# Layer norm, attention and a mixture of experts in one kernel: statistics of the input by bn_stats and bn_aggr, three of four parts normalized on GpSimd

### What does this kernel compute?

```python
def _layernorm(x, axis=-1, eps=1e-05):
    m = jnp.mean(x, axis=axis, keepdims=True)
    v = jnp.var(x, axis=axis, keepdims=True)
    return (x - m) / jnp.sqrt(v + eps)
...
# attention: 16 heads of 64, x is (4, 1024, 128) float32
scores = jnp.einsum('nbsd,nbSd->nbsS', K, Q) / jnp.sqrt(jnp.float32(d))
scores = jnp.triu(scores)
scores = jnp.where(scores == 0, jnp.finfo(jnp.float32).min, scores)
attn = jax.nn.softmax(scores, axis=-1)
inp_down = jnp.einsum('bse,ned->nbsd', inputs, WV_down)
v_down = jnp.einsum('nbss,nbsd->nbsd', attn, inp_down)
V = jnp.einsum('nbsd,nde->nbse', v_down, WV_up)
delta_e = jnp.mean(V, axis=0)
return inputs + delta_e
...
x = L0_attn_inputs
xn = _layernorm(x, axis=-1)
s = _L0_attn_ref(xn, L0_attn_WQ, L0_attn_WK, L0_attn_WV_down, L0_attn_WV_up)
g = _silu(_L0_ffn_ref(xn, ...))      # 16 experts, top 2 of each token
x = x + s * g
```

### What does the change do?

VectorE takes the mean and the variance of each tile by `bn_stats` and `bn_aggr` (16 instructions for a part of eight tiles) in place of two sums over the whole part, a subtraction over the whole part, and ScalarE's square. ScalarE still takes the root; four small VectorE instructions (there were six) correct it and give its inverse. The first part is normalized by eight VectorE instructions, one for a tile, and PE turns a tile as soon as it is there; the other three parts are normalized by GpSimd, also tile by tile. ScalarE's list at the start has a new order. In the diff, lines that only rename semaphores are left out.

```diff
 # GpSimd, after its constants
+            for c in range(1, 4):
+                pool.wait_ge(root_ready, c + 1)
+                for t in range(PART * c, PART * (c + 1)):
+                    nc.gpsimd.tensor_scalar(xn[:, t, :], x_sb[:, t, :], mean_var[:, t, 0:1], stat[:, 3, t:t + 1],
+                                            ALU.subtract, ALU.mult).then_inc(xn_ready, 1)
...
 # ScalarE
             def root(c):
                 t = slice(PART * c, PART * (c + 1))
-                act.wait_ge(var_ready, c + 1)
-                nc.scalar.activation(stat[:, 3, t], stat[:, 2, t], ACT.Sqrt, bias=eps_t[:, :], scale=1.0 / EMB).then_inc(std_ready, 1)
+                act.wait_ge(var_ready, PART * (c + 1))
+                nc.scalar.activation(stat[:, 0, t], mean_var[:, t, 1], ACT.Sqrt, bias=eps_t[:, :], scale=1.0).then_inc(std_ready, 1)
...
-            square(0)
             root(0)
-            square(1)
+            root(1)
+            root(2)
             copy_first_xnT()
-            root(1)
-            square(2)
+            root(3)
             copy_first(0)
             copy_first(1)
-            root(2)
-            square(3)
-            root(3)
...
 # PE
             pe.wait_ge(consts, 2)
-            pe.wait_ge(xn_ready, 1)
             for t in range(PART):
+                pe.wait_ge(xn_ready, t + 1)
                 ins = nc.tensor.transpose(ps[:, 4 * BANK + t * P:4 * BANK + (t + 1) * P], xn[:, t, :], ident[:, :])
...
                 elif kind == "N":
-                    pe.wait_ge(xn_ready, idx + 1)
+                    pe.wait_ge(xn_ready, PART * (idx + 1))
...
 # VectorE
-            def centre(c):
-                t = slice(PART * c, PART * (c + 1))
+            def statistics(c):
                 dve.wait_ge(x_in[c], 16)
-                step(nc.vector.tensor_reduce(stat[:, 0, t], x_sb[:, t, :], axis=AXIS_X, op=ALU.add))
-                step(nc.vector.tensor_scalar(stat[:, 1, t], stat[:, 0, t], 1.0 / EMB, None, ALU.mult))
-                nc.vector.tensor_tensor(xn[:, t, :], x_sb[:, t, :], per_token(1, c), ALU.subtract).then_inc(centred, 1)
-            def sum_squares(c):
-                dve.wait_ge(squared, c + 1)
-                nc.vector.tensor_reduce(stat[:, 2, PART * c:PART * (c + 1)], sq[:, c % 2], axis=AXIS_X, op=ALU.add).then_inc(var_ready, 1)
-            def normalize(c):
+                for t in range(PART * c, PART * (c + 1)):
+                    nc.vector.bn_stats(parts[:, t % PART, :], x_sb[:, t, :]).then_inc(stats_in, 1)
+                dve.wait_ge(stats_in, PART * (c + 1))
+                for t in range(PART * c, PART * (c + 1)):
+                    ins = nc.vector.bn_aggr(mean_var[:, t, :], parts[:, t % PART, :])
+                    ins.then_inc(var_ready, 1)
+            def roots(c):
                 t = slice(PART * c, PART * (c + 1))
                 dve.wait_ge(std_ready, c + 1)
-                step(nc.vector.reciprocal(stat[:, 4, t], stat[:, 3, t]))
...
-                nc.vector.tensor_tensor(xn[:, t, :], xn[:, t, :], per_token(4, c), ALU.mult).then_inc(xn_ready, 1)
+                step(nc.vector.reciprocal(stat[:, 1, t], stat[:, 0, t]))
+                step(nc.vector.scalar_tensor_tensor(out=stat[:, 2, t], in0=mean_var[:, t, 1], scalar=EPS, in1=stat[:, 1, t], op0=ALU.add, op1=ALU.mult))
+                step(nc.vector.scalar_tensor_tensor(out=stat[:, 2, t], in0=stat[:, 2, t], scalar=-0.5, in1=stat[:, 1, t], op0=ALU.mult, op1=ALU.mult))
+                nc.vector.scalar_tensor_tensor(out=stat[:, 3, t], in0=stat[:, 2, t], scalar=1.5, in1=stat[:, 1, t],
+                                               op0=ALU.add, op1=ALU.mult).then_inc(root_ready, 1)
-            centre(0)
-            centre(1)
-            sum_squares(0)
-            normalize(0)
-            sum_squares(1)
-            centre(2)
-            normalize(1)
-            sum_squares(2)
-            centre(3)
-            normalize(2)
-            sum_squares(3)
-            normalize(3)
+            statistics(0)
+            roots(0)
+            dve.wait_ge(root_ready, 1)
+            for t in range(PART):
+                nc.vector.tensor_scalar(xn[:, t, :], x_sb[:, t, :], mean_var[:, t, 0:1], stat[:, 3, t:t + 1], ALU.subtract, ALU.mult).then_inc(xn_ready, 1)
+            for c in range(1, 4):
+                statistics(c)
+                roots(c)
```

More of the change, by code:

```diff
@@ L177, in program @@
         wk_sb = sb("wk_sb", [P, PAIRS, P])
-        stat = sb("stat", [P, 6, TILES])
+        stat = sb("stat", [P, 4, TILES])
+        parts = sb("parts", [P, PART, 6])
+        mean_var = sb("mean_var", [P, TILES, 2])
         eps_t = sb("eps_t", [P, 1])
@@ L204, in program @@
         final_buf = sb("final_buf", [P, 3, FINAL, EMB])
-        sq = pair_buf[:, :, :].rearrange("p a (t e) -> p a t e", e=EMB)
         vs = pair_buf
@@ L228, in program @@
         dve_step, pool_step, chain_step = sem("dve_step"), sem("pool_step"), sem("chain_step")
-        centred, squared, var_ready, std_ready = sem("centred"), sem("squared"), sem("var_ready"), sem("std_ready")
+        stats_in, var_ready, std_ready, root_ready = sem("stats_in"), sem("var_ready"), sem("std_ready"), sem("root_ready")
         xn_ready, xnT_ps, xnT_ready = sem("xn_ready"), sem("xnT_ps"), sem("xnT_ready")
@@ L801, in step @@
                 dve.wait_ge(dve_step, steps[0])
-            def per_token(row, c):
-                return stat[:, row, PART * c:PART * (c + 1)].unsqueeze(2).to_broadcast([P, PART, EMB])
-            def centre(c):
-                t = slice(PART * c, PART * (c + 1))
+            def statistics(c):
                 dve.wait_ge(x_in[c], 16)
-                step(nc.vector.tensor_reduce(stat[:, 0, t], x_sb[:, t, :], axis=AXIS_X, op=ALU.add))
-                step(nc.vector.tensor_scalar(stat[:, 1, t], stat[:, 0, t], 1.0 / EMB, None, ALU.mult))
-                nc.vector.tensor_tensor(xn[:, t, :], x_sb[:, t, :], per_token(1, c), ALU.subtract).then_inc(centred, 1)
@@ L819, in normalize @@
+            def roots(c):
                 t = slice(PART * c, PART * (c + 1))
                 dve.wait_ge(std_ready, c + 1)
-                step(nc.vector.reciprocal(stat[:, 4, t], stat[:, 3, t]))
-                step(nc.vector.tensor_scalar(stat[:, 5, t], stat[:, 2, t], 1.0 / EMB, EPS, ALU.mult, ALU.add))
-                step(nc.vector.tensor_tensor(stat[:, 5, t], stat[:, 5, t], stat[:, 4, t], ALU.mult))
-                step(nc.vector.tensor_tensor(stat[:, 5, t], stat[:, 5, t], stat[:, 4, t], ALU.mult))
@@ L825, in normalize @@
-                step(nc.vector.tensor_scalar(stat[:, 5, t], stat[:, 5, t], -0.5, 1.5, ALU.mult, ALU.add))
-                step(nc.vector.tensor_tensor(stat[:, 4, t], stat[:, 4, t], stat[:, 5, t], ALU.mult))
-                nc.vector.tensor_tensor(xn[:, t, :], xn[:, t, :], per_token(4, c), ALU.mult).then_inc(xn_ready, 1)
-            centre(0)
-            centre(1)
-            sum_squares(0)
-            normalize(0)
-            sum_squares(1)
-            centre(2)
-            normalize(1)
```

### What did one profiled run look like?

How to read it: one execution, slowest core, us unless ns; L and a number is a source line. 1 busy time by engine, 2 the same in 40 slices (tenths; PEclk the granted TensorE clock), 3 DMA queues, 4 the chain that set the end, 5 groups by cost and what they waited for, 6 DMA issues and landing times. The chain is left out here.

```text
span 927.9 us, 13573 instructions
## 1 busy us (share of the span) xinstructions
PE 862.9 (93%) x4289; PEld 462.6 (50%) x4290; DVE 748.8 (81%) x1624; ACT 662.4 (71%) x1359; POOL 201.9 (22%) x246
## 2 busy tenths in 40 slices
PE   3899699999999999999999999999999999999966
PEld 1463234444455556555555555545554444445544
DVE  7748989999887877777787778788898899888833
ACT  3558488989777677667676677888886888777722
POOL 1000088777000000000000000000035045554512
PEclk9679699999899999999999999999998999999978
DMA  9601112333223212222222211211122122211220
GB/s 324 197 1 46 47 46 71 99 98 98 77 64 88 72 69 46 69 70 91 47 69 69 91 24 47 70 46 47 47 63 75 46 81 80 80 69 36 69 69 23
DMA packets 117094, 67.72 MB, mean 73 GB/s; under 512 B 69408, under 2 KB 110368, under 8 KB 112672
## 3 DMA queue, kind: packets, MB, share of 16 engines
q1 hardware_dynamic: 112928, 58.47, 21.5%
q0 software_dynamic: 4096, 8.40, 2.9%
HBM read 16.52 MB, written 50.33 MB: 72 GB/s over the span
## 5 line engine op out<-in xcount | busy, mean ns | idle before, releaser
L665 PE MATMUL ps<-qT,kT 64*128 64x512 f32 (+3 forms) x1536 | 492.3, 543 | 22.2 <-DVE all_nmax L899 21.8
L608 ACT ACTIVATE ex<-masked,all_nmax 128x512 f32<-128x512 f32 (+7 forms) x512 | 391.3, 766 | 45.3 <-DVE all_nmax L899 41.3
L899 DVE CUSTOM_DVE_ANT_0 masked<-ps,zero_mark 128x512 f32<-128x512 f32 (+7 forms) x512 | 367.1, 751 | 12.2 <-DVE zero_mark L889 7.1
L889 DVE TENSOR_SCALAR zero_mark<-ps 128x896 bf16<-128x896 f32 (+4 forms) x224 | 213.4, 971 | 53.3 <-PE ps L665 47.2
L665 PEld LDWEIGHTS ps<-qT,kT 64*128 64x128 f32 x1536 | 171.5, 192 | 115.3 <-issue 54.8
L592 ACT ACTIVATE copied_sc<-ps 128x1024 bf16<-128x1024 f32 (+3 forms) x160 | 125.2, 784 | 103.5 <-PE ps L665 88.8
L889 DVE TENSOR_SCALAR zero_mark<-copied_sc 128x1024 bf16<-128x1024 bf16 (+3 forms) x160 | 65.3, 409 | 66.6 <-ACT copied_sc L592 66.0
L440 POOL TENSOR_TENSOR all_diag<-all_diag,all_esum 128x128 f32<-128x128 f32 (+1 forms) x5 | 2.1, 414 | 469.3 <-DMA all_diag<-exps_dram 469.3
L608 ACT ACTIVATION_READ_ACCUMULATOR ex<-masked,all_nmax 128x1 f32 x512 | 97.0, 189 | 0.0
L672 PEld LDWEIGHTS ps<-swapped_tri,swapped_ident 64*128 64x128 bf16 x512 | 39.5, 96 | 112.5 <-issue 107.6
L672 PE MATMUL ps<-tri_bf,ident_bf 64*128 64x128 bf16 x512 | 89.2, 220 | 0.0
(11 more groups left out here) (120 smaller groups left out, 633.2 us busy)
## 6 DMA issues: line engine op xcount, KB each, us to landing
exps_dram<-ex SPq DMA_DIRECT2D x32, 1024.0 KB, 3.9
routed_dram<-zero_row SPq DMA_DIRECT2D x1, 5120.0 KB, 26.3
xg<-routed_dram SPq DMA_DIRECT2D x10, 512.0 KB, 4.0
expert_out_dram<-shared SPq DMA_DIRECT2D x10, 512.0 KB, 3.2
x_sb<-x_dram SPq DMA_DIRECT2D x4, 512.0 KB, 5.2
out_dram<-x_sb SPq DMA_DIRECT2D x8, 256.0 KB, 3.1
gate_up_sb<-gate_up_dram SPq DMA_DIRECT2D x1, 1536.0 KB, 8.2
down_sb<-down_dram SPq DMA_DIRECT2D x1, 1024.0 KB, 8.9
```

Of the source, the lines that this page charges most:

```text
L608: ins = nc.scalar.activation(ex[:, s, h * SEQ + P * i:(h + 1) * SEQ], masked[:, n % MASKED, off:off + width(i)], ACT.Exp, bias=all_nmax[:, ...
L665: return nc.tensor.matmul(ps[:, at + lo:at + hi], kT[d, s, P * i:P * (i + 1)], qT[d, s, P * i + lo:P * i + hi], start=True, stop=lo > 0)
L889: nc.vector.tensor_scalar(cut(zero_mark[:, n % 4, :], n, w), src, 0.0, NEG, ALU.is_equal, ALU.mult).then_inc(marked, 1)
L899: ins = nc.vector.tensor_tensor_reduce(out=masked[:, n % MASKED, off:off + width(i)], in0=place(("item", k), off, width(i)), in1=zero_mark ...
```

### What were the times without the change?

| | before |
|---|---|
| time, median of 3 (lowest to highest) | 930.9 us (928.56 to 933.54) |
| the profiled execution: its own time, its span | 929.77 us, 927.9 us |
| PE busy | 862.9 us, 93% of the span |
| DVE busy | 748.8 us, 81% |
| ACT busy | 662.4 us, 71% |
| GpSimd (POOL) busy | 201.9 us, 22% |
| mean granted clock of TensorE | 0.957 of full speed |

### Faster or slower?

Change in run time: -0.6%.

The changed kernel took 925.08 us (median of 11, 917.19 to 929.86), the kernel before 929.87 us (median of 11, 928.42 to 937.22). The ratio is 0.994, 95% interval 0.9915 to 0.9965: 0.6% faster, about 5.6 us (4.8 by the two medians), clear of zero, though single executions of the two kernels overlap. Every ratio leaves out the executions of either kernel that fell in a slower state of the chip, at a lower granted clock or over 1.5% above that kernel's fastest one; medians and ranges are over all executions unless the text says otherwise. The profiled execution took 925.29 us, with a span of 923.4 us against 927.9 before.

A forecast was written before the change was run, and what follows sets the result against it. VectorE was taken to bound the start, and PE at half clock the stretch behind it. Saving 2.3 us, losing about 1 and gaining 2 to 3 more made about 4 us: 927 us, range 917 to 934.

The forecast's parts named there:

- the wait: At the start, PE's 2.27 us idle until VectorE frees a slot for item 3 goes away: 2.3 us saved.
- VectorE's own work: At the start, about 3.9 us per part plus 1.5 for the first part's normalization; VectorE free near 22, not 30.7 us.
- Most of it off the path: At the start, most of VectorE's 8 us gains nothing: ScalarE copies the first turns only after root(2), near 18 us.
- The sum: Whole kernel: 2.3 us saved, about 1 lost, 2 to 3 more gained, about 4 us in all.
- the later scores: At the start, first projection about a microsecond later, scores at 25 to 26 us instead of 24.23: about 1 us lost.
- The clock's term: PE's half-clock stretch behind the start should be somewhat shorter without the idle time: 2 to 3 us gained.
- The other side: PE, idle about 11 to 18 us, runs projections and first items at half clock: about 936 us; chance of slower 0.14.

### Why was the prediction right, and where its sizes were off?

The change lets VectorE leave the statistics earlier, so that the first mark came at 27.57 in place of 30.70 us. The forecast was about 4 us faster (927 us, 917 to 934), by way of a wait of PE that goes away; measured were 925.08 us against 929.87, ratio 0.994 (0.9915 to 0.9965).

**The main cause.** Before the change PE stood idle for 2.27 us at 31 us, waiting for VectorE's first masked maximum, and in that wait its granted clock fell to 1.2 GHz, from 32.1 to 56.0 us, a stretch in which PE is the limit. After the change VectorE is there in time, the wait is gone, the scores that had waited (item 3) start at 31.32 in place of 33.45 us, and PE held 2.4 GHz to 37.2 us. Two kinds of run show that the gain hangs on this wait. With passes of VectorE added to the changed kernel, so that the first mark began at 30.82 us and PE waited 2.81 us, it took 933.59 us, ratio 1.0043 (1.0008 to 1.0077), and nothing of the gain was left; with the mark at 31.76 us it took 935.15 us, ratio 1.0082 (1.0051 to 1.0113). And in the kernel before the change, with all of VectorE's work as it was and only four more matmuls for PE to do during its wait, the time was 922.29 us, ratio 0.9935 (0.9906 to 0.9964).

**Wait or clock.** In that last kernel it is the clock: item 3 started at 33.45 us as before, yet the clock stayed at 2.4 GHz to 55 us, and its trace was 10.5 us ahead at the thirteenth maximum. How the changed kernel's own gain divides was not separated. It was 2.1 us ahead at the first maximum, too early for the clock to have done much, and 2.6 us at the thirteenth, when its half clock from 37.2 to 57.7 us and the other's from 32.1 to 56.0 us were both over. The executions point to both shares as well. Among those with a mean granted clock of 0.956 to 0.959, 18 of the kernel before took 929.4 us in the mean and 7 of the changed one 926.1 us. That is 3.3 us faster at an equal mean clock, while all the executions that the ratios count differ by 5.7 us in the mean (929.0 us for 46, 923.4 us for 11). An equal mean clock does not say where the half clock lies, and a part of it costs nothing, as in the router's part (about 85 to 112 us), where VectorE is the limit, so these 3.3 us are not the wait's alone.

The Trainium skill, "TensorE: Matmul & The Clock Gate", section "Terms", puts the penalty of throttled time at that time multiplied by one minus the clock's ratio. An estimate by that page for the 23.9 us of half clock before is 12 us; the traces agree roughly, since the kernel with the filled gap, which lacks this stretch up to 55 us, was 10.0 us ahead at the ninth maximum.

**VectorE's own work: right in total.** Forecast were 1.7 us for eight bn_stats, 0.9 for eight bn_aggr, 1.3 for the root and its corrections, 1.5 for the first part's normalization, and VectorE free at 22 us. Measured: 1.64, 0.64, 1.2 and 2.13 us, and free at 20.8 us. The first part's normalization cost 0.6 us more than forecast, the other terms less.

**Most of it off the path: right.** The first turn came at 8.92 us (9.5 forecast), the first projection at 17.65 (18), behind ScalarE's third root, the first scores at 25.41 (25 to 26) and the first mark at 27.57 (27). With the first turn held back to 15.07 us the kernel took 922.77 us, ratio 0.9923 (0.9892 to 0.9954), so turning early is worth nothing that can be measured. With the three parts normalized on VectorE in place of GpSimd, whose share was not in the forecast's sum, it took 927.18 us, ratio 0.9947 (0.9914 to 0.998): GpSimd's part brings nothing that can be measured, since VectorE would have been idle for most of that time.

**The sum: right in total, mis-sized in its terms.** It counted 2.3 us for the wait, took off 1 for the later scores, and added 2 to 3 for a somewhat shorter half clock. Wait and later scores together gave 2.1 us, not 1.3: the scores began 1.18 us later, but item 3 began 2.13 us earlier, since it now follows item 2 without a break. The clock's term was too large for the stretch it was meant for: the half clock was shorter (20.5 in place of 23.9 us), but from the first to the thirteenth maximum the lead grew by only 0.5 us, to 2.6. It was 1.5 us in the router's part and nothing at 161 us. Between 200 and 700 us the profiled pair differ by about 1.1 us, and 2.9 us of their final 4.5 arise between 701 and 729 us, where the kernel before has a stretch of half clock, 711.4 to 718.2 us, that the changed one lacks. So the total of 4 us against a measured 5 came out in part by luck: the forecast's picture of a lead that is won at the start and kept was wrong, and in the profiled pair most of the difference arises where the forecast had nothing.

**The other side.** The forecast named PE's idle time up to the first projection as the danger, with projections at half clock and 936 us. The idle time came (6.55 us), and the projections were slow: the first Q projection took 3.75 us, as long as a projection at a granted clock of 0.50 (3.76 us at 53 us) and nearly twice one at 1.00 (1.98 us at 28.4 us), although the windows give 1.00 there. But the idle time did not cause it. The first Q projection took 3.75 us before the change as well, and 3.75 us with the first turn held back to 15.07 us and 0.78 us of idle time. Only the first K projection was longer than before, 3.06 against 2.57 us, half a microsecond that is part of the later first scores; with the turn held back it took 3.10 us. The half clock behind it lay at the same 37 to 58 us.

**What stays open.** Why the clock fell at 37.2 us in the changed kernel, with PE busy without a gap since 25.4 us, and in the kernel with the filled gap only at 55 us, was not found. The kernel whose mark was held at 30.82 us came out 0.4% slower than the kernel before and not equal to it, and its trace lost its lead only at 144 to 157 us, so by what way the late mark costs there, and whether the added passes cost something too, is open. Each kernel has one trace, and where its later half clock falls in other executions was not seen. Nor can single executions be explained: their mean granted clock ran from 0.956 to 0.969 over 11 executions of the changed kernel, and their times from 929.86 to 917.19 us with it; of the kernel before, only one execution in 52 had a clock of 0.965 or more, of the changed one four in 11.

### What carries over to other kernels?

A short wait of TensorE can cost more than its length when the granted clock falls in it (here 2.27 us, and 6 us of the whole kernel once it was filled), and the price then stands in the PE-bound stretch behind it, where the profile shows PE at 100% and no wait at all; compare the granted clock window by window, not only the waits. Work taken from an engine pays only up to the next thing that it waits for: of the ten microseconds that VectorE gained here 6.77 turned into idle time, because ScalarE's list held the first copy behind roots of later parts. And a lead seen at one point of a trace is no saving until it is followed to the end: 6.5 us at 52 us were 2.6 us at 61 and 1.1 us at 466.

### What did the runs show of the hardware?

One gap of 2.27 us in the first 34 us, filled or not, changed the whole kernel by 0.65%, and half clock lasted 24 us with PE busy throughout from 33.45 us on. Gaps of 2.63 and 2.81 us in other kernels were likewise followed by half clock, but 6.55 us of idle time ahead of the first projection did not move the stretch that came later.

GpSimd and VectorE slow each other. Groups of GpSimd by line, in the kernel whose first mark was held at 30.82 us, from 14 to 20.5 us and from 21.2 to 30.9 us, where VectorE makes its full passes (busy us, mean ns):

```profile
L367 POOL TENSOR_SCALAR xn<-x_sb,mean_var,stat 128x128 f32<-128x128 f32 x9 | 7.0, 800 | 8.7 <-DVE stat L817 8.7
...
L367 POOL TENSOR_SCALAR xn<-x_sb,mean_var,stat 128x128 f32<-128x128 f32 x7 | 9.9, 1421 | 0.0
```

```profile
L829 DVE TENSOR_TENSOR pair_buf<-x_sb 128x1024 f32<-128x1024 f32 x7 | 9.4, 1338 | 0.2
```

One tile took GpSimd 0.80 us beside bn_stats and bn_aggr and 1.42 us beside VectorE's two-input passes, which themselves took 1.34 us in place of 1.22 us for a subtraction of the same shape, with one operand broadcast, with GpSimd idle. The Trainium skill, "GPSIMD Engine Reference", section "Specifications", says that GpSimd's SBUF interfaces are shared with VectorE and contended by instructions with two SBUF inputs; this trace agrees, with the two numbers above. With VectorE idle, in the changed kernel from 21 to 27 us, a tile took GpSimd 0.79 us; VectorE itself takes 0.27 us for one.
